# Moving the norm, the gate and the expert choice into the edge loop, and re-dealing the inverse list, the expert weighting and the output of a GNN and mixture-of-experts kernel

## The chip, the cores and the metric

The kernel runs on one core of a Trainium2 chip. The metric is the device time of one execution in microseconds, as the median of several. TensorE is called PE here, VectorE DVE, ScalarE ACT, GpSimd POOL and SyncE SP. Loads of weights into PE's array are shown as PEld.

## What is computed

The reference is a graph layer followed by a mixture-of-experts layer over 6250 nodes of 256 features, with 100000 edges sorted by their target:

```python
x = x + gnn(layernorm(x))                 # per edge: silu(feat_src[src] + feat_dst[dst]), 8 heads,
                                          # softmax over the edges of a target, weighted sum of values
y = layernorm(x)                          # the x2 of the kernel; y is the experts' input
gate_logits = y @ gate_w + gate_b         # 16 experts
topk_vals, topk_idx = top_k(gate_logits, 2)
topk_w = softmax(topk_vals)
h = relu(y @ w1[e] + b1[e]);  expert_out = h @ w2[e] + b2[e]
z = y + sum over the two experts of topk_w * expert_out
out = x + layernorm(z) * gamma + beta
```

## The kernel before, in words

The nodes lie in 53 tiles of 120 (TT, TP), x stays in SBUF as `node_x`. The kernel has these stages, one after the other, and each engine has its own instruction stream, tied to the others by semaphores.

- **Projections** (to about 205 us): the table of source features and values (`sv_table`, rows of 2 KB) and that of target features are written to HBM.
- **The edge loop** (`sum_tiles`, `gather_tiles`, `edge_tiles`, `weigh_tiles`, about 205 to 1404 us): a period for each of the 53 node tiles, each with 16 columns of 128 edges in four chunks. POOL issues 16 gathers of `sv_table` rows a period into a ring of three buffers (L798); a buffer's chunk comes free when PE has summed it three periods later. PE adds the target features and transposes the gathered ones (L957, L962), ACT applies silu (L1256), PE makes scores (L974 to L982), ACT copies them (L1265), DVE finds the running maxima with two scans (L1604, L1606) and the differences (L1611), ACT takes the exponential (L1271), PE transposes it (L991), DVE weighs the values (L1633), PE sums them (L1001) with one-hot matrices that DVE makes (L1618). A tile passes through several periods: what is summed in period k is added to `node_x` in period k + 1, followed by the statistics of the new x2 (L1653 to L1665). PE, ACT and DVE run their streams in the written order, so an instruction that waits holds all behind it.
- **Norm and gate** (`normalize_batch`, `top_two`, 1404 to 1493 us): when the last x2 is known ACT takes the roots, normalizes all 53 tiles into `node_h` (L1370), SP stores them as `y_table`, PE transposes them (L1093), ACT copies (L1381), PE multiplies by the gate's weights (L1101), and DVE finds the two best of 16 per node (L1938 to L1946), all in batches of eight tiles. DVE makes constants for the routing (L1927 to L1933) before its first batch.
- **Routing** (1493 to 1527 us): on DVE, with two rounds on PE, the place of each of the 12500 (node, expert) pairs in lists padded to 128 per expert, 114 tiles (MT) of tokens in all.
- **The inverse list** (1527 to 1586 us): which pair stands at each place, as 106 (S2) matrix products of one-hot matrices. POOL makes the row part (`mark_rows`, L847), DVE the tile part with both digits of the pair's row (`mark_places`, L2022, L2024), in bf16, six slots a batch; PE multiplies (L1126). Then DVE adds beta to `node_x` in one instruction (L2042).
- **The experts** (1604 to 2067 us): for each of the 114 tiles POOL gathers the tokens from `y_table` (L860, four tiles ahead), PE transposes (L1136), ACT copies (L1390), PE applies w1 (L1147), ACT the relu (L1402), PE applies w2 (L1158), DVE adds b2 (L2050), and POOL scatters the rows to `results` in HBM (L866). In POOL's stream the scatter of a tile stands ahead of the gather of a later one. SP loads the weights of an expert when its number changes, into three buffers (L679 to L683), released by PE and by `eout_ready`.
- **The output** (2067 to 2200 us): in nine batches with three pairs of buffers POOL's queue reads both results of each node (L885), DVE does five passes over them (L2060, L2064, L2068, L2079, L2083) and SP stores (L707). A pair of buffers is read into again when its store is complete.

## Time and profile before

| | us |
|---|---|
| median of 3 executions | 2199.65 (2195.62 to 2200.05) |
| the profiled execution | 2201.45 |
| its span, first to last instruction | 2199.6 |
| busy in the span: PE | 1747.3 (79%) |
| DVE | 1098.7 (50%) |
| ACT | 770.7 (35%) |
| POOL | 1316.0 (60%) |
| mean granted PE clock | 0.900 of 2.4 GHz |

Busy times are of the whole span and average over stages that differ much. Times in the text are microseconds from the span's start. A row of a view names the line of the kernel, the engine, the operation, and what is written from what.

### The profile page before, as it was taken

The page shows a single profiled execution, that of the slowest core. Times are in us where ns is not written, and L with a number is a line of the kernel's source. Part 1 is how long each engine was busy: PE and PEld are TensorE (multiplying, and loading weights), DVE is VectorE, ACT ScalarE, POOL GpSimd, SP SyncE. Part 2 cuts the span into 40 slices and gives each one's busy share as a digit, 9 for nine tenths or more (in the row PEclk, how much of TensorE's full clock was granted, in tenths as well). Part 3 has the DMA queues.
Part 4 walks back from the last instruction along what each step waited for, and adds up shares of the span by engine and source line. Part 5 has one row for each costly group of instructions (what it writes and reads, how often), then busy time and mean ns, then how long its engine had stood idle before and what let it go on. Part 6 is the DMA issues. An engine that isn't in the chain of part 4 may idle for free.

```text
span 2199.6 us, 33945 instructions
## 1 busy us (share of the span) xinstructions
PE 1747.3 (79%) x10963; PEld 1274.4 (58%) x10963; DVE 1098.7 (50%) x2238; ACT 770.7 (35%) x1455; POOL 1316.0 (60%) x1345
## 2 busy tenths in 40 slices
PE   5996789898889988889898988682379999899500
PEld 3553456555556655556565655581179888788400
DVE  4462465666656665657565666418721111011298
ACT  2443343434334433334343443440033333333200
POOL 2645777777777777777777776003955544444310
PEclk9998999999999999999999999755589999999855
DMA  9546787877787777887877888221042344755565
GB/s 261 159 134 190 228 235 229 232 222 230 219 232 225 233 226 228 227 236 226 230 230 234 229 237 190 58 66 60 5 161 69 125 138 131 256 190 187 127 160 125
DMA packets 184262, 405.63 MB, mean 184 GB/s; under 512 B 31484, under 2 KB 96236, under 8 KB 184060
## 3 DMA queue, kind: packets, MB, share of 16 engines
q0 software_dynamic: 82992, 266.38, 42.2%
q1 hardware_dynamic: 76710, 93.80, 14.3%
q10 hardware_dynamic: 24486, 44.54, 7.5%
q8 instruction: 36, 0.59, 0.1%
q14 instruction: 38, 0.31, 0.0%
HBM read 353.42 MB, written 54.38 MB: 185 GB/s over the span
## 4 chain that ended last, share of the span: by engine, by line
PE 31%; POOL 29%; DMA 16%; issue 14%; DVE 8%; ACT 1%; SPq 1%; POOLq 0%; DVEq 0%; ACTq 0%
POOL mem L798 25%; DMA mem<-sv_table,idx 9%; PE psum L1147 8%; PE psum L1158 7%; PE psum L1001 5%; PE psum L923 3%; POOL mem L847 2%; PE psum L962 2%; PE psum L1101 2%; DMA mem<-results 2%; DMA mem<-in_w 2%; DMA mem<-y_table,token_rows 2%; PE psum L925 1%; PE psum L957 1%; PE psum L1136 1%
## 5 line engine op out<-in xcount | busy, mean ns | idle before, releaser
L798 POOL DMA_INDIRECT mem<-sv_table,idx x848 | 907.0, 1070 | 263.5 <-issue 252.3
L1001 PE MATMUL psum<-mem 128*120 128x264 f32 x1696 | 438.7, 405 | 1.4 <-DVE mem L1643 1.4
L1256 ACT ACTIVATE mem<-psum 128x1024 f32<-128x1024 f32 x212 | 216.9, 1023 | 547.0 <-PE psum L962 546.5
L1001 PEld LDWEIGHTS psum<-mem 128*120 128x120 f32 x1696 | 313.4, 194 | 61.0 <-issue 1.8
L962 PE MATMUL psum<-ident,mem 128*128 128x128 f32 x1696 | 236.8, 285 | 133.0 <-DMA mem<-sv_table,idx 132.8
L957 PE MATMUL psum<-mem 120*128 120x512 bf16 x1272 | 313.4, 382 | 14.2 <-DVE mem L1597 14.2
L962 PEld LDWEIGHTS psum<-ident,mem 128*128 128x128 f32 x1696 | 199.5, 145 | 203.7 <-DMA mem<-sv_table,idx 182.5
L2050 DVE TENSOR_TENSOR mem<-psum,mem 128x256 f32<-128x256 f32 x114 | 48.4, 425 | 413.9 <-PE psum L1158 413.9
L1633 DVE TENSOR_TENSOR mem<-mem,psum 128x1024 f32<-128x1024 f32 x212 | 244.5, 1215 | 1.8
L866 POOL DMA_INDIRECT results<-mem,result_rows x114 | 112.6, 987 | 204.9 <-DVE mem L2050 169.1
L1147 PE MATMUL psum<-mem 128*128 128x128 f32 x1824 | 227.7, 278 | 7.0 <-DMA mem<-in_w 4.0
L1604 DVE TENSOR_TENSOR_SCAN mem<-mem 128x640 f32<-128x640 bf16 x53 | 79.1, 1493 | 296.9 <-ACT mem L1266 296.9
L1147 PEld LDWEIGHTS psum<-mem 128*128 128x128 f32 x1824 | 216.2, 194 | 10.8 <-DMA mem<-in_w 3.9
L1158 PE MATMUL psum<-mem 128*128 128x256 f32 x912 | 217.5, 382 | 0.0
L957 PEld LDWEIGHTS psum<-mem 120*128 120x128 bf16 x1272 | 120.8, 98 | 148.5 <-DVE mem L1597 14.3
L1402 ACT ACTIVATE mem<-psum,b_of 128x128 f32<-128x128 f32 x456 | 130.1, 369 | 187.9 <-PE psum L1147 187.9
L1158 PEld LDWEIGHTS psum<-mem 128*128 128x128 f32 x912 | 166.1, 192 | 18.2
L1618 DVE TENSOR_TENSOR mem<-iota_bf,rel_col 128x960 f32<-128x960 bf16 x106 | 122.5, 1156 | 97.9 <-PE psum L1001 95.5
L847 POOL TENSOR_SCALAR mem<-iota_f,mem 120x128 bf16<-120x128 f32 x106 | 66.5, 645 | 150.9 <-DVE mem L1998 149.8
L860 POOL DMA_INDIRECT mem<-y_table,token_rows x114 | 124.0, 1088 | 39.8 <-issue 35.5
L1390 ACT COPY mem<-psum 128x256 f32<-128x256 f32 x114 | 42.5, 373 | 208.6 <-PE psum L1136 208.6
L974 PE MATMUL psum<-mem,attn_pad 128*32 128x512 f32 x848 | 103.2, 605 | 4.2 <-issue 3.1
(238 smaller groups left out, 1889.7 us busy)
## 6 DMA issues: line engine op xcount, KB each, us to landing
mem<-in_w SPq DMA_DIRECT2D x78, 512.0 KB, 5.4
mem<-rel_rows ACTq DMA_DIRECT2D x53, 480.0 KB
mem<-sv_table,idx POOLq DMA_INDIRECT x848, 4.2
sv_table<-mem SPq DMA_DIRECT2D x53, 240.0 KB, 2.5
mem<-results POOLq DMA_DIRECT2D x12, 840.0 KB, 10.2
d_table<-mem SPq DMA_DIRECT2D x53, 180.0 KB, 2.1
mem<-d_table ACTq DMA_DIRECT2D x53, 180.0 KB, 6.6
mem<-mask_rows ACTq DMA_DIRECT2D x212, 40.1 KB
```

Source lines behind the costliest of these rows:

```text
L798: pool.indirect_dma_start(ring[b][:, j, 0:2 * D], None, sv_table, bass.IndirectOffsetOnAxis(idx[b][:, j:j + 1], 0)).then_inc(gathered[b][c ...
L860: pool.indirect_dma_start(tok[i % TKB], None, y_table, bass.IndirectOffsetOnAxis(token_rows[:, i:i + 1], 0)).then_inc(tok_loaded[i % TKB], 16)
L866: pool.indirect_dma_start(results, bass.IndirectOffsetOnAxis(result_rows[:, i:i + 1], 0), eout[i % ER], None).then_inc(eout_stored[i % ER] ...
L957: pe.matmul(z[:, kk, :], fdp[q][0:TP, m * D + kk * P:m * D + (kk + 1) * P], relT[q][0:TP, c * EC:(c + 1) * EC], start=(m == 0), stop=False)
L962: ins = pe.matmul(z[:, kk, j * P:(j + 1) * P], ring[b][:, c * J + j, kk * P:(kk + 1) * P], ident[:, :], is_transpose=True, start=False, st ...
L1001: ins = pe.matmul(acc_bank[0:TP, 0:ACC], onehot[:, j, :], ring[b][:, j, D:SLOT], start=(j == 0), stop=(j == TC - 1))
L1147: ins = pe.matmul(bank[2 + b][:, f * P:(f + 1) * P], w1_sb[w][:, k, f * P:(f + 1) * P], tokT[b][:, k, :], start=(k == 0), stop=(k == KB - 1))
L1158: ins = pe.matmul(bank[4 + b][:, 0:D], hidT[b][:, f, :], w2_sb[w][:, f, :], start=(f == 0), stop=(f == FB - 1))
L1256: act.activation(ring[b][:, c * J:(c + 1) * J, 0:D].rearrange("p j (k e) -> p j k e", k=KB), zT[c % 2].rearrange("p k (j e) -> p j k e", j ...
L1402: ins = act.activation(hidT[b][:, f, :], bank[2 + b][:, f * P:(f + 1) * P], ACT.Relu, bias=b1_of[:, f, bass.ds(i, 1)])
L1618: dve.tensor_tensor(onehot[:, a:a + TC // 2, :], iota_bf[:, 0:TP].unsqueeze(1).to_broadcast([P, TC // 2, TP]), rel_col[:, bass.ds(i * TC + ...
L1633: dve.tensor_tensor(v, v, w[:, c, :, 0:H].unsqueeze(3).to_broadcast([P, J, H, FH]), ALU.mult).then_inc(msg_ready, 1)
```

## The change

- **In the edge loop**, per period, for tiles further behind: ACT takes the root of one tile's variance (`take_root_y`), DVE makes scale and shift (`scale_y`), ACT normalizes the tile into `y_buf` and stores it to `y_table` (`normalize_y`, `store_y`), PE transposes it (`turn_y`), ACT copies (`keep_yT`), PE multiplies by the gate's weights (`gate_tile`), ACT copies the 16 logits (`keep_gate`), and DVE adds the bias and finds and keeps the two best (`add_gate`, `top_values`, `top_places`, `keep_top`). After the last real period there are seven more instead of three. The loop's written-out head has eight periods instead of five. The stage of norm and gate after the loop is gone (it moves into the other branch, for graphs with many edges at a node, which does not run here).
- **Inverse list**: in f32, five slots a batch. DVE makes both one-hot matrices of a batch with two broadcast comparisons, POOL multiplies the tile part by the pair's own row number, PE multiplies matrices of 114 columns instead of 228.
- **Experts**: the two weights of a node are stored beside y in `y_table` (rows of 258 values, a DMA from SP in pieces of 8 bytes), so they come with the tokens. DVE picks the weight by the side of the pair, and makes weight x expert output + y (y for the first pair alone); `eout_ready` is given after that.
- **Output**: `got` holds both results of all nodes. SP reads all of them, issued at once, then stores. DVE adds the two, takes the statistics and makes scale and shift, ACT normalizes, POOL multiplies by gamma, DVE adds x + beta, and SP stores; nine batches.

```diff
@@ pool, inverse list
-            def mark_rows(c):
-                ...
-                for s in range(a, z):
-                    ins = pool.tensor_scalar(one_row[c % 3][0:TP, s - a, :], iota_f[0:TP, :], slot_f[0:TP, 0, s:s + 1], None, ALU.is_equal)
+            for c, (a, z) in enumerate(inverse_batches):
+                to = one_tile[c % 3][0:TP, 0:z - a, :]
+                pool.wait_ge(ones_ready, c + 1)
+                pool.tensor_tensor(to, to, own_row[0:TP, a:z].unsqueeze(2).to_broadcast([TP, z - a, MT]),
+                                   ALU.mult).then_inc(ones_weighted, 1)
@@ dve, inverse list, mark_places
+                dve.tensor_tensor(one_row[c % 3][0:TP, 0:m, :], iota_f[0:TP, :].unsqueeze(1).to_broadcast([TP, m, P]),
+                                  slot_f[0:TP, 0, a:z].unsqueeze(2).to_broadcast([TP, m, P]), ALU.is_equal)
+                dve.tensor_tensor(one_tile[c % 3][0:TP, 0:m, :], iota_f[0:TP, 0:MT].unsqueeze(1).to_broadcast([TP, m, MT]),
+                                  slot_f[0:TP, 1, a:z].unsqueeze(2).to_broadcast([TP, m, MT]), ALU.is_equal).then_inc(ones_ready, 1)
@@ pe, edge loop
+                def turn_y(i, k):
+                    pe.wait_ge(y_ready, i + 1)
+                    ...
+                def gate_tile(i, k):
+                    pe.wait_ge(yT_ready, i + 1)
+                    ...
@@             def period(i, k, n):   (pe)
+                        if c == 2 and 6 <= k <= TT + 5:
+                            gate_tile(i - 6, k - 6)
+                        if c == 3 and 5 <= k <= TT + 4:
+                            turn_y(i - 5, k - 5)
@@             def period(i, k, n):   (act)
+                    if 6 <= k <= TT + 5:
+                        keep_yT(i - 6, k - 6)
+                    if k >= 7:
+                        keep_gate(i - 7, k - 7)
                     if real:
                         silu_chunk(i, 0, k)
+                    if 4 <= k <= TT + 3:
+                        take_root_y(i - 4, k - 4)
+                    if 5 <= k <= TT + 4:
+                        await_y(i - 5, k - 5, n(2, -5))
                     if behind:
                         act.wait_ge(diff_done, i)
                         act.activation(Dm, Dm, ACT.Exp).then_inc(exp_done, 1)
                         normalize_h(i - 1, (k - 1) % 2)
+                    if 5 <= k <= TT + 4:
+                        normalize_y(i - 5, k - 5)
...
@@ sp, output
+            for c, (a, z) in enumerate(last_batches):
+                full = min(z, TT - 1)
+                for h in range(2):
+                    at = RB + h * TT * TP
+                    sp.dma_start(got[h][0:TP, a:full, :],
+                                 results[at + a * TP:at + full * TP, :].rearrange("(t p) d -> p t d", p=TP)).then_inc(out_gathered[c // 2], 16)
...
@@ dve, experts, keep_eout
+                dve.tensor_scalar(tok_weight[q][:, 0:1], t[:, D:D + 1], side_of[:, 0, bass.ds(i, 1)], None, ALU.mult).then_inc(tok_weighted, 1)
+                dve.tensor_scalar(t[:, 0:D], t[:, 0:D], side_of[:, 0, bass.ds(i, 1)], None, ALU.mult).then_inc(tok_weighted, 1)
...
                 dve.wait_ge(expert_done, i + 1)
-                dve.tensor_tensor(eout[b], bank[4 + turns(2)[0]][:, 0:D], b2_row[turns(WR)[0]], ALU.add).then_inc(eout_ready, 1)
+                dve.tensor_tensor(eout[b], bank[4 + q][:, 0:D], b2_row[turns(WR)[0]], ALU.add).then_inc(tok_weighted, 1)
+                dve.wait_ge(tok_weighted, i * 4 + 4)
+                dve.scalar_tensor_tensor(out=eout[b], in0=eout[b], scalar=tok_weight[q][:, 1:2], in1=t[:, 0:D],
+                                         op0=ALU.mult, op1=ALU.add).then_inc(eout_ready, 1)
@@ dve, output
+                    link2(dve.tensor_tensor(got[0][0:TP, a:z, :], got[0][0:TP, a:z, :], got[1][0:TP, a:z, :], ALU.add))
...
@@ pool, output
+                pool.wait_ge(out_normed, c + 1)
+                pool.tensor_tensor(got[1][0:TP, a:z, :], got[0][0:TP, a:z, :],
+                                   gamma_sb[0:TP, :].unsqueeze(1).to_broadcast([TP, z - a, D]), ALU.mult).then_inc(out_scaled, 1)
```

## Rows read from the trace of the kernel before

**Rows 1.** Stages: start:end, us, busy us (instructions) by engine, clock, DMA share, GB/s
```profile
300.00:1380.00 1080.00, 963.42 (x6420) 646.53 (x6421) 673.90 (x976) 432.37 (x537) 831.30 (x777) 0.97 0.80 226
1493.00:1531.00 38.00, 6.25 (x22) 3.55 (x22) 33.79 (x62) 0.00 (x0) 12.46 (x18) 0.54 0.05 15
1531.00:1590.00 59.00, 22.33 (x100) 12.05 (x100) 43.71 (x200) 0.00 (x0) 55.30 (x89) 0.50 0.15 51
1604.00:2067.00 463.00, 439.57 (x2964) 401.26 (x2964) 48.44 (x114) 173.77 (x571) 221.57 (x227) 0.98 0.48 156
2067.00:2199.60 132.60, 0.00 (x0) 0.00 (x0) 110.33 (x327) 2.70 (x9) 17.60 (x20) 0.51 0.63 146
```
**Rows 2.** Waits, 300 to 1380 us: who waited for whom, us, times, longest
```profile
POOL mem L798 <- issue: 226.3, 743, 0.3
...
PE psum L962 <- DMA mem<-sv_table,idx: 114.8, 84, 4.2
...
POOL mem L798 <- PE psum L1001: 10.4, 34, 0.3
```
**Rows 3.** Timeline of one period, 763 to 770 us: start, duration, instruction, idle before
```profile
764.02 1.49 DVE L1604 TENSOR_TENSOR_SCAN mem<-mem 128x640 f32<-128x640 bf16 x1 [4.77 <-ACT mem L1266]
764.13 2.14 POOL L798 DMA_INDIRECT mem<-sv_table,idx  x1 [0.30 <-issue]
...
766.43 1.28 ACT L1271 ACT_TABLE_LOAD   x1
...
767.80 0.63 ACT L1271 ACTIVATE mem<-mem 128x512 f32<-128x512 f32 x1
...
768.10 0.95 POOL L798 DMA_INDIRECT mem<-sv_table,idx  x1 [0.30 <-issue]
...
769.14 0.60 PE L991 MATMUL psum<-ident,mem 128*128 128x128 f32 x4
```
**Rows 4.** Timeline of DVE from the loop's end to the first use of the choice
```profile
1405.94 0.17 DVE L1665 COPY mv<-mv_one 120x2 f32<-120x2 f32 x1
...
1409.50 0.29 DVE L1927 TENSOR_TENSOR before_bf<-upper,ident 128x128 bf16<-128x128 f32 x1
...
1412.34 0.07 DVE L1931 MEMSET mem<- 128x16 f32 x1
...
1492.91 1.04 DVE L1959 TENSOR_TENSOR mem<-iota_f,mem 128x848 f32<-128x848 f32 x1
```
**Rows 5.** Groups by line and shape, 1404 to 1493 us: busy us, mean ns, idle before
```profile
L1370 ACT ACTIVATE mem<-node_x,sd,rstd 120x256 f32<-120x256 f32 x53 | 26.7, 589 | 1.2 <-DVE sd L1925 1.2
```
**Rows 6.** Lines L847, L773: count, duration ns min/median/max, first and last start, shape
```profile
L847 POOL TENSOR_SCALAR mem<-iota_f,mem x106: 590/602/1550, 1517.5 to 1584.5; 120x128 bf16<-120x128 f32 x106
...
L773 POOL TENSOR_TENSOR mem<-mem x53: 667/670/1539, 31.5 to 195.3; 120x256 f32<-120x256 f32 x53
```
**Rows 7.** Timeline: around 151, around 1524 and around 1588 us
```profile
151.34 1.44 DVE L1510 TENSOR_TENSOR mem<-mem,base_f 128x896 f32<-128x896 f32 x1
...
1524.16 2.02 PE L1117 MATMUL psum<-mem 16*128 16x114 f32 x8 [25.07 <-DVE mem L2010]
...
1587.94 14.29 DVE L2042 TENSOR_TENSOR node_x<-node_x,beta_sb 120x13568 f32<-120x13568 f32 x1
1588.70 14.44 POOL L860 DMA_INDIRECT mem<-y_table,token_rows  x1 [3.63 <-DVEq L2039]
```
**Rows 8.** Waits, 1606 to 2066 us
```profile
POOL results L866 <- DVE mem L2050: 169.1, 96, 7.9
...
PE psum L1136 <- DMA mem<-y_table,token_rows: 12.3, 14, 1.9
```
**Rows 9.** Groups, 2067 to 2199.6 us; DMA queues, 2060 to 2199: packets, MB, share
```profile
L2060 DVE SCALAR_TENSOR_TENSOR mem<-mem,top_w 120x256 f32<-120x256 f32 x53 | 21.8, 480 | 19.0 <-DMA mem<-results 19.0
...
q0 software_dynamic: 3824, 13.20, 42.8%
q1 hardware_dynamic: 6395, 6.40, 17.6%
```

449 lines of the change are left out of this document (262 added, 187 removed).

## Prediction, made before the changed kernel had run

> **What bounds the kernel now.** I read the busy time by stage first: it gives each stage its length and its busiest engine. The edge loop (300 to 1380 us) has PE busy for 963.4 of 1080 us and POOL for 831.3; the experts (1604 to 2067) have PE busy for 439.6 of 463; the output (2067 to 2199.6) has DVE busy for 110.3 of 132.6 with PE silent; routing and the inverse list lie between, with the clock at half (0.50 to 0.54) [rows 1]. Then the waits say who is late in the loop. POOL's queue waits for nothing but its own issue, 226.3 us in pieces of 0.3; what it is said to wait for on PE (10.4 us in 34 pieces) has the same 0.3 us each. PE waits 114.8 us for gathered rows [rows 2]. So POOL sets the pace of the loop: 777 gathers in 1080 us are 1.39 us each, 22.2 us for the 16 of a period. PE's 116.6 idle us, over 777 / 16 = 48.6 periods, are 2.4 us a period. Third, the timeline of one period and of the stage's end shows what stands in line around the new instructions.
>
> **Part 1, norm, gate and two best go into the loop.** Today the last x2 of the loop is known at 1405.9 and the comparison that uses the chosen experts starts at 1492.9: 87.0 us [rows 4]. In between ACT spends 26.7 us on 53 normalizations [rows 5], and it, PE and DVE hand over batch by batch. This goes. What stays is the chain of the last tile: a root (0.3), two small DVE steps (0.4), a normalization (0.6), two transposes (0.5 at the lower clock), copy (0.4), four gate instructions (0.8), copy (0.25) and five small DVE steps (1.1), 4.4 us, and half as much again for the tiles just ahead of it in the same queues and the hand-overs: about 8 us. The constants of L1927 to L1931, which now hide under the gate, come onto the path: 1409.5 to 1412.4 [rows 4], 2.9 us, and two steps of 106 elements for own_row, 0.4, and 0.4 of gaps: 3.7 us. The part gives 87.0 - 8 - 3.7 = **75 us** (bounds 70 to 79).
>
> **Part 2, what the loop pays.** A period gets about nine small DVE instructions for one removed (+1.3 us), on ACT a table load with a root, a normalization, two copies and a store (+3.3), on PE two transposes and four gate instructions (+0.7; two expert-stage transposes take 0.4). DVE and ACT have the room: 673.9 and 432.4 of 1080 us busy [rows 1]. Two places matter.
>
> *The exponential.* In the period shown the table for it is loaded at 766.43 in 1.28 us, it starts at 767.80, and PE transposes its result at 769.14 without having waited [rows 3]. Now the root comes ahead of it, with its own load: 1.28 + 0.25 later, in full, for the load of today ends only just as the differences arrive. PE therefore waits about 0.9 us, because 0.6 us of spare time stood between the exponential's end (768.43) and PE. With its 0.7 us of new work PE needs 1.6 us more per period and has 2.4: POOL stays the bound, at nothing, with 0.8 us of cover left. Queued behind that wait on PE are the sums that free the gather buffers, but POOL runs nearly a period behind what they permit. In DVE's queue the new steps delay the weighing by 0.7 us and eat idle time ahead of the next scan.
> The Trainium skill (ScalarE: Activation LUTs, What ACT_TABLE_LOAD costs) prices a switch at 1283 ns and about 1380 ns of drain. The trace agrees with the first figure; between load and exponential it shows no such drain in 766.43 to 767.80. By the page's full price PE's wait would be 1.4 us longer and the slack of 2.4 us overdrawn; this is a rival below.
>
> *POOL's interruptions.* A gather that starts beside the scans takes 2.14 us [rows 3]. With 0.95 us and 0.3 of issue 16 gathers would last 20.0 us, so interruptions cost 2.2 us of a period, against some 7.9 us of DVE instructions with two SBUF inputs or at double rate. The new ones of that sort last 0.4 to 0.5 us: +0.12 us a period, **+6 us** over 53 (bounds 0 and 53 x 0.35 = 19; no gain, as nothing leaves POOL).
>
> **Part 3, the inverse list.** Routing (38 us [rows 1]) stays; the copy of the weights, 0.2 us, lies in DVE's wait for PE. Their store in pieces of 8 bytes has some 90 us until POOL asks for it; no row shows its like, and with its cover gone it could cost up to 20 us, for the range alone. Today the lists run from 1526.8 to 1586.2, 59.4 us, bound by POOL's 106 comparisons of 602 ns (median) [rows 6]. After: 21.2 batches, each with two DVE instructions of 640 and 570 elements, at 14293 / 13568 = 1.05 ns an element and 0.16 us to start, 1.6 us, and one POOL product of 570. A POOL product of 256 takes 0.67 us [rows 6]. With 0.1 to 0.5 us of that fixed the 570 take 0.9 to 1.4 us; I take 1.3, since the two-input form reads twice. Do the two overlap? Beside DVE instructions with two inputs a comparison went to 1550 ns from 602 [rows 6]; L2042 kept a token gather for 14.44 us; and DVE's L1510 took 1.44 us for 896 elements beside a POOL product, where 1.10 would do [rows 7]. So they take turns, and a batch costs 1.6 + 1.2 = 2.8 us, 59 us in all, plus 1 to fill. PE must keep up in f32: 8 f32 instructions of L1117 end within 2.0 us [rows 7], so a product (two instructions) takes 0.5 us at 1.2 GHz and 106 take 53 us, under DVE and POOL. The forecast is **+1 us** (from -6, where PE sets it, to +7, with POOL at 1.4 and gaps). The addition of beta with the first token gather behind it, 14.4 us [rows 7], is untouched.
> The Trainium skill (SBUF — State Buffer, the two separate sides) states this rule against the change: the pair of ports shared by the two engines is an exclusive lock when DVE has two SBUF inputs and GpSimd reads SBUF. The rows above agree. Without the lock this stage would be PE's or DVE's.
>
> **Part 4, weights and y at the experts.** DVE gets four more steps a tile, 1.2 us, in a tile of about 4 us in which it is busy 0.42; room enough. But the last one, 0.45 us and 0.1 of hand-over, stands between the result and its store. POOL waits for that result, 169.1 us in all, and has the next token gather queued behind it; PE waits 12.3 us for tokens in 14 places [rows 8]. Each of these can grow by up to 0.55 us, 7.7 us, and weight loads freed by the same signal start 0.55 us later. Most of the 114 tiles do not wait at all. I take **+5 us** (0 to 15).
>
> **Part 5, the output.** Today DVE has five passes over 53 tiles; one is 21.8 us [rows 9], and reads wait until buffers are stored. After: two additions at 1.05 ns an element are 0.54 us a tile, statistics, aggregates and reciprocals 110.3 - 4 x 21.8 = 23.1 us as before: 52 us of DVE; ACT 53 x 0.59 = 31 us; POOL 53 tiles at 0.52 to 0.67, 28 to 35 us. Additions and products take turns: 29 + 32 = 61 us with the 23 of statistics beside them. No engine is the bound then. The transfers are: 13.2 MB read took 42.8% and 6.4 MB written 17.6% of this 139 us window, 59.5 and 24.5 us of all 16 engines [rows 9], 84 us that nothing removes. All reads now stand ahead of all writes in SP's queue, so the last batch lands about 62 us after the start and then needs 1.9 + 2.4 + 0.6 on DVE, 0.7 for the root, 4.1 on ACT, 4 to 4.7 on POOL, 1.9 on DVE, and its store, 16 + 5 us: about 83, beside the 84. With 2 us to start and 2 to land: 88 us for 132.6, **-44 us** (-50 to -35).
>
> **Sum.** -75 + 6 + 1 + 5 - 44 = -107 us. The profiled execution took 2201.45 us (a span of 2199.6 and 1.85 around it): 2094.5. It stands 1.8 us above the median of 2199.65, so against that: **2092 us**. Bounds added up one way: 2199.65 - 79 + 0 - 6 + 0 - 50 = 2065; the other: 2199.65 - 70 + 19 + 7 + 15 - 35 = 2136. Not all fall together; the forecast's own range is 2070 to 2120.
>
> **Rivals.**
> *PE takes over the loop* (0.14). The slack is exceeded: the switches of tables cost more than the load, or the 2.4 us lie where the new wait can't use them (an exponential that is late because its gathers were late). For it: of the slack only 0.8 us is left, and it is a mean. Against: PE's waits come at all four chunks and POOL never waits for PE. With none of the slack usable the whole 1.6 us come on top (+85); with about half of it, 0.9 us x 53 = +48, which I take: **2140 us**.
> *The lists run in parallel* (0.12). Lock or not, PE is granted 2.4 GHz, its 106 products take half, and DVE's 21.2 x 1.6 = 34 us are the bound: 60 - 34 = 26 us better, **2066 us**. For it: dense f32 work on PE. Against: the rows on turns above.
> *The output stays bound by engines* (0.08). POOL at 0.67 us a tile that never overlaps DVE's work of 52 us, and 16 of tail: 103 us for 88, **2107 us**.
> *Slower than before* (0.03). The order in which ACT waits for DVE's scale and for PE's transposes inside the loop makes a ring through three engines, so each period waits for hand-overs. It decides from the point where new waits exceed PE's slack of 2.4 us by 107 / 53 = 2.0 us, 4.4 us a period; at 5 us of waits it is 2199.65 + 53 x 0.6 = **2231 us**. Against: every new step uses a result of the period before.
> *The forecast* holds 0.58; 0.05 is for what I don't see.
>
> **How the numbers follow.** The likeliest is the forecast, 2092 us. The range for 8 in 10 is 2060 to 2135: it takes in the quick lists and the output rival and leaves most of PE's takeover and the slow case out. A difference under 0.2% (4.4 us) could not be told from no change; no case but a chance sum lies there: 0.01. Slower 0.03, faster 0.96.
>
> **What would show it.** Right: gathers still wait for issue alone, at 1.39 to 1.41 us each; the chosen experts are compared within 13 us of the last x2; in the lists DVE and POOL busy add up to about the stage; the output is near 88 us with the DMA share above 0.9. Wrong: POOL waits for PE's sums by more than 0.3 us a time; PE waits for the exponential by over 1 us; PE's clock at 1.0 in the lists; expert tiles longer than today; a gap of transfers in the output.

## The result

The changed kernel took 2084.42 us (median of 4; 2076.33 to 2086.93), the kernel before 2199.85 on the same chip: a ratio of 0.9472 (95% interval 0.9448 to 0.9496), 115 us less. 2092 with a range of 2060 to 2135 had been forecast. The total came within 8 us, but two of its terms missed by over 16 us, in opposite directions. By stage, in the profiled executions (spans of 2199.6 and 2081.2 us):

| stage | before | after | difference | forecast |
|---|---|---|---|---|
| start to first gather | 202.7 | 205.0 | +2.3 | 0 |
| first to last gather of the loop | 1165.0 | 1147.2 | -17.8 | +6 |
| last gather to the first comparison of the chosen experts | 125.2 | 54.4 | -70.8 | -75 |
| routing | 34.0 | 33.6 | -0.4 | 0 |
| inverse list | 59.3 | 51.2 | -8.1 | +1 |
| list to first token tile on PE | 18.8 | 18.7 | -0.1 | 0 |
| experts | 461.3 | 465.2 | +3.9 | +5 |
| output | 133.3 | 105.9 | -27.4 | -44 |

The stages of the kernel after, with the columns of [rows 1]:

```profile
300.00:1380.00 1080.00, 984.31 (x6784) 672.83 (x6781) 717.10 (x1324) 556.46 (x788) 815.29 (x778) 0.98 0.82 233
1440.20:1491.50 51.30, 39.13 (x212) 35.33 (x212) 49.57 (x45) 0.00 (x0) 34.51 (x22) 0.74 0.21 70
1510.00:1975.30 465.30, 437.71 (x2964) 398.53 (x2964) 175.11 (x570) 174.13 (x571) 221.34 (x226) 0.99 0.50 155
1975.30:2081.20 105.90, 0.00 (x0) 0.00 (x0) 62.05 (x142) 29.45 (x62) 30.76 (x10) 0.50 0.84 183
```

In the loop PE and ACT do more than before (984 for 963 us, 556 for 432), POOL is busy for less (815.29 for 831.30) with one gather more: the gathers themselves became shorter, though nothing was taken from POOL. In the lists the rows of POOL and DVE add up to 84 us in 51, where the forecast wanted about the stage; the section on the list shows that these rows contain time in which one engine waits for the other. The output has DMA engines at 0.84, not the 0.9 that the forecast wanted.

The waits from 300 to 1380 us, against [rows 2]:

```profile
POOL mem L823 <- issue: 231.5, 759, 0.3
PE psum L974 <- DMA mem<-sv_table,idx: 40.1, 33, 3.4
PE psum L1003 <- ACT mem L1342: 25.7, 35, 4.7
POOL mem L823 <- PE psum L1013: 5.8, 19, 0.3
```

POOL still waits for its own issue alone. PE's wait for gathered rows fell from 114.8 to 40.1 us, and it now waits for the exponential (L1342) 35 times.

One period, against [rows 3]:

```profile
739.41 0.95 POOL L823 DMA_INDIRECT mem<-sv_table,idx  x1 [0.30 <-issue]
...
740.63 1.55 DVE L1691 TENSOR_TENSOR_SCAN mem<-mem 128x640 f32<-128x640 bf16 x1 [4.85 <-ACT mem L1329]
740.66 0.95 POOL L823 DMA_INDIRECT mem<-sv_table,idx  x1 [0.30 <-issue]
...
743.15 1.28 ACT L1289 ACT_TABLE_LOAD   x1
...
744.76 1.28 ACT L1342 ACT_TABLE_LOAD   x1
...
746.05 0.63 ACT L1342 ACTIVATE mem<-mem 128x512 f32<-128x512 f32 x1
...
746.73 0.44 PE L1003 MATMUL psum<-ident,mem 128*128 128x128 f32 x2 [0.71 <-ACT mem L1342]
```

The root (L1289) with its table stands ahead of the exponential's, as forecast, and PE waits 0.71 us here. The exponential starts at 746.05, 0.01 us after its load has ended: the drain of about 1380 ns that the Trainium skill (ScalarE: Activation LUTs, What ACT_TABLE_LOAD costs) adds to a switch is not in these rows either. And the gather that starts 0.03 us after the scan takes 0.95 us, where the one of [rows 3], 0.11 us after it, took 2.14. The section on the loop comes back to this.

The end of the loop on DVE, against [rows 4]:

```profile
1390.92 0.42 DVE L1740 TENSOR_TENSOR node_x<-node_x,mem 120x256 f32<-120x256 f32 x1
...
1392.34 0.17 DVE L1750 BATCH_NORM_AGGREGATE mv_pair<-stats 120x2 f32<-120x6 f32 x1
...
1400.17 0.15 DVE L1779 CAST choice<-top_at_one 10x2 f32<-10x2 uint32 x1
1402.93 0.29 DVE L2077 TENSOR_TENSOR before_bf<-upper,ident 128x128 bf16<-128x128 f32 x1 [2.61 <-issue]
...
1404.79 1.47 DVE L2082 MEMSET mem<- 128x1696 f32 x1 [0.42 <-DVE mem L2081]
...
1406.58 2.11 DVE L2087 TENSOR_TENSOR mem<-iota_f,choice 128x848 f32<-128x848 f32 x2
```

The output on DVE, POOL and SP's queue:

```profile
1986.15 0.69 DVE L2192 TENSOR_TENSOR mem<-mem 120x512 f32<-120x512 f32 x1 [12.58 <-DMA mem<-results]
1987.83 1.19 DVE L2192 TENSOR_TENSOR mem<-mem 120x1024 f32<-120x1024 f32 x1
2000.99 1.76 DVE L2192 TENSOR_TENSOR mem<-mem 120x1536 f32<-120x1536 f32 x1 [9.88 <-DMA mem<-results]
...
2036.17 4.16 DVE L2192 TENSOR_TENSOR mem<-mem 120x1792 f32<-120x1792 f32 x1 [3.57 <-DMA mem<-results]
...
2053.32 2.02 DVE L2192 TENSOR_TENSOR mem<-mem 120x1792 f32<-120x1792 f32 x1
...
2062.84 7.88 POOL L901 TENSOR_TENSOR mem<-mem,gamma_sb 120x1792 f32<-120x1792 f32 x2 [3.69 <-ACT mem L1495]
2066.84 7.69 DVE L2208 TENSOR_TENSOR mem<-mem,node_x 120x1792 f32<-120x1792 f32 x2 [5.31 <-POOL mem L901]
2074.93 1.78 SPq L737 DMA_DIRECT2D out<-mem  x1
```

DVE waits at the first batch, and then at every second: one semaphore (a counter that the transfers raise and DVE waits on) stands for the reads of two batches. When the last rows landed is not in DVE's waits, as DVE came late to them, but in the rate of the DMA engines, here from 2030 to 2050 us in 40 pieces of half a microsecond:

```profile
GB/s 178 219 203 184 186 182 225 193 184 184 217 199 186 184 227 197 182 186 221 182 186 213 213 184 209 324 358 358 365 358 365 360 363 365 344 360 361 369 354 362
```

Reads go at about 195 GB/s and stores at 360; the last read has landed at about 2042.5, 67.2 us after the stage's start. DVE starts on its last batch at 2053.32, 10.8 us later, and from there to the end it is 27.9 us: 105.9 in all.

### The profile page after: what moved, and what is told of

The parts are those of the page before. It is cut to its first block, busy times and chain, and to the rows that moved or that the text cites. A ratio compares the mean times of both kernels' runs of the same rounds, so it can differ in the third digit from the quotient of the medians.

```text
span 2081.2 us, 35470 instructions
## 1 busy us (share of the span) xinstructions
PE 1713.1 (82%) x11069; PEld 1256.9 (60%) x11069; DVE 1201.9 (58%) x2543; ACT 886.1 (43%) x1711; POOL 1279.7 (61%) x1250
## 4 chain that ended last, share of the span: by engine, by line
PE 43%; POOL 15%; issue 13%; DMA 11%; DVE 9%; ACT 3%; SPq 3%; ACTq 1%; POOLq 0%; DVEq 0%
POOL mem L823 14%; PE psum L1013 9%; PE psum L1178 8%; PE psum L1189 7%; DMA mem<-sv_table,idx 6%; PE psum L969 5%; PE psum L974 4%; PE psum L936 3%; PE psum L986 2%; SPq L727 2%; DMA mem<-y_table,token_rows 2%; DMA mem<-in_w 2%; DVE mem L2152 2%; ACT L1289 1%; PE psum L938 1%
## 5 line engine op out<-in xcount | busy, mean ns | idle before, releaser
L823 POOL DMA_INDIRECT mem<-sv_table,idx x848 | 889.0, 1048 | 264.8 <-issue 258.4
L1013 PE MATMUL psum<-mem 128*120 128x264 f32 x1696 | 421.3, 392 | 0.8 <-DVE mem L1730 0.8
L969 PE MATMUL psum<-mem 120*128 120x512 bf16 x1272 | 318.9, 387 | 18.1 <-DVE mem L1684 18.1
L1013 PEld LDWEIGHTS psum<-mem 128*120 128x120 f32 x1696 | 298.4, 186 | 53.2 <-issue 1.0
L974 PE MATMUL psum<-ident,mem 128*128 128x128 f32 x1696 | 229.4, 279 | 55.2 <-DMA mem<-sv_table,idx 55.2
L889 POOL DMA_INDIRECT results<-mem,result_rows x114 | 112.7, 989 | 208.4 <-DVE mem L2183 163.2
L969 PEld LDWEIGHTS psum<-mem 120*128 120x128 bf16 x1272 | 121.4, 99 | 153.9 <-DVE mem L1684 18.2
L1328 ACT COPY mem<-psum 128x512 f32<-128x512 f32 x53 | 31.1, 586 | 190.2 <-PE psum L994 190.2
## 6 DMA issues: line engine op xcount, KB each, us to landing
mem<-mask_rows ACTq DMA_DIRECT2D x212, 40.1 KB
```

The lines of the kernel that those rows point to most:

```text
L823: pool.indirect_dma_start(ring[b][:, j, 0:2 * D], None, sv_table, bass.IndirectOffsetOnAxis(idx[b][:, j:j + 1], 0)).then_inc(gathered[b][c ...
L969: pe.matmul(z[:, kk, :], fdp[q][0:TP, m * D + kk * P:m * D + (kk + 1) * P], relT[q][0:TP, c * EC:(c + 1) * EC], start=(m == 0), stop=False)
L974: ins = pe.matmul(z[:, kk, j * P:(j + 1) * P], ring[b][:, c * J + j, kk * P:(kk + 1) * P], ident[:, :], is_transpose=True, start=False, st ...
L1013: ins = pe.matmul(acc_bank[0:TP, 0:ACC], onehot[:, j, :], ring[b][:, j, D:SLOT], start=(j == 0), stop=(j == TC - 1))
```

## Experiments on the loop

Times of the runs below are on several chips, where the kernel before took 2200.26 to 2206.03 us (medians), so runs are compared by their ratio to the kernel before on the same chip.

From the starts and durations of all gathers and scans in the two traces I took a law to be tested. Let p be the time from the start of a gather to the start of the first scan; gathers follow each other at 1.25 us. For p from 0 to 1.20 the next gather lasts p + 1.00 us in place of 0.95: it starts beside the scan and gets on only when the scan ends. From p = 1.21 the next gather is in first, lasts 0.95, and it is the scan that takes 1.53 to 1.56 for 1.49. In the kernel before, 22 of 52 scans lay at 1.0 to 1.2, the worst place, and none past it; after, 5 did, 22 lay at 0 to 0.4 and 17 at 1.21 or more, 16 of which cost nothing. The gathers beside the first scan that took over 1.46 us were lengthened by 37.4 us in all before and by 12.1 after (these are the "us lost" below; with the shorter ones it is 42 and 18). All 848 gathers fell from 907.0 to 889.0 us: of the 25 us won beside the first scan 7 went elsewhere, and the rest is the 18 us. To test it, the first scan of each period of the kernel before was to be moved, with nothing else changed. The first two runs were still expected from a coarser form of the law (harmful from 0.3 to 1.1, harmless beside a gather's start); p + 1.00 stands first in the expectation of the third.

**A copy of zeros ahead of the scan.**

```diff
                    dve.wait_ge(score_kept, i + 1)
+                    dve.memset(b1_of.rearrange("p k i -> p (k i)")[:, 0:288], 0.0)
```

> The kernel before, with one added DVE fill of 288 scratch elements (about 0.30 us) between the arrival of the scores and the first scan of each period; nothing else differs. It asks why the gathers of the loop ran faster in the changed kernel (889 us of POOL for 848 against 907). Theory of the phase: a scan that starts 0.3 to 1.1 us after a gather's start holds back the next gather, one that starts beside a gather's start holds back none; before, 22 of the 52 first scans start 1.0 to 1.2 us behind a gather. A shift of 0.3 us takes these out of the harmful stretch and brings others in: the gathers beside the first scan lose about 23 us instead of 37, and the loop gets 14 us shorter (5 to 30). Rival, the pace has another cause (the instructions added on ACT and PE, or the longer written-out head): gathers as before within 3 us, time within 4 us of before. Rival, the chain is what counts: 53 x 0.3 = 16 us longer.

Measured: 2209.87 us, ratio 1.0034 (1.0012 to 1.0056); the stretch of gathers 1177.2 us, 50.4 us lost beside the first scan. The sign was missed. One place in its rows:

```profile
698.88 0.95 POOL L798 DMA_INDIRECT mem<-sv_table,idx  x1 [0.30 <-issue]
699.91 0.30 DVE L1603 MEMSET b_of<- 128x288 f32 x1 [5.90 <-ACT mem L1266]
700.12 1.43 DVE L1605 TENSOR_TENSOR_SCAN mem<-mem 128x640 f32<-128x640 bf16 x1
700.13 2.17 POOL L798 DMA_INDIRECT mem<-sv_table,idx  x1 [0.30 <-issue]
```

The scan starts 1.24 us after a gather, past the bound, and yet the next gather takes 2.17. The scan's row behind a memset shows 1.43 us for 1.49; if it starts 0.06 us late, p is 1.18, and p + 1.00 fits. But another 21 gathers started 0.07 to 0.12 us ahead of the scan's row, while the memset ran, where by the law a gather is in first, and took 2.26 to 2.30 us each, 28 us more in all. Without these 28 the run would have lost 22 us beside the first scan, not 50.

**The same with two memsets, about 0.6 us.**

```diff
+                    dve.memset(b1_of.rearrange("p k i -> p (k i)")[:, :], 0.0)
+                    dve.memset(spare_row[:, :], 0.0)
```

> The kernel before, with two added DVE fills (456 and 114 scratch elements, about 0.60 us) ahead of the first scan. Theory of the phase: the 22 scans at 1.0 to 1.2 us come to lie about 0.4 us behind the following gather's start, at the cheap end of the harmful stretch (0.6 us each), those at 0.6 to 1.0 leave it, those at 0.2 to 0.6 stay in it: about 30 us lost instead of 37, 7 us shorter (15 shorter to 5 longer), so less gained than by 0.3 us. Rivals: as before within 4 us if the phase does not matter; 53 x 0.6 = 32 us longer if the chain through the scans sets the period.

Measured: 2186.53 us, ratio 0.9917 (0.9885 to 0.9949); in the profiled execution, the slowest of seven (2200.02), the stretch is 1158.9 and 27.1 us are lost beside the first scan. More work on DVE made the kernel 17 us faster, for 7 forecast and 15 at most. Its longer memset didn't keep POOL out:

```profile
1195.92 0.44 DVE L1603 MEMSET b_of<- 128x456 f32 x1 [4.80 <-ACT mem L1266]
1196.00 0.95 POOL L798 DMA_INDIRECT mem<-sv_table,idx  x1 [0.30 <-issue]
1196.33 0.15 DVE L1604 MEMSET spare_row<- 128x114 f32 x1
```

All 26 gathers that started inside this memset, more than 0.08 us ahead of the scan, took 0.95 us. So a memset isn't to be counted as a scan, and what held the 21 gathers of the run before stays open. As neither run moved the scan alone for certain, I took an instruction that reads one input and writes six values.

**One bn_stats ahead of the scan, kernel before.**

```diff
+                    dve.bn_stats(b1_of.rearrange("p k i -> p (k i)")[0:TP, 0:6], iota_f[0:TP, 0:128])
```

> The kernel before, with one bn_stats of 128 values (one SBUF input, output of 6 values into scratch) ahead of the first scan of each period on DVE: the scan starts about 0.2 to 0.3 us later, and what delays it reads one input alone, so it should not hold POOL itself, as the memset of the earlier run did. Theory of the phase: a gather of POOL lasts p + 1.00 us when the scan started p us after the start of the gather ahead of it, up to p = 1.2; from there the next gather is in first and loses nothing. In the kernel before 22 of 52 scans start at p = 1.0 to 1.2, so most of them move past 1.2: gathers lengthened beside the first scan fall from 37 us to about 15, and the time goes to about 2182 us (2172 to 2192; ratio 0.991). Rival (what is lost depends on how long the scans last, not on when they start): the lengthened gathers stay at 37 us and the time at 2200 (ratio 1.000 to 1.002). Rival (anything on DVE ahead of the scan costs its own length): 53 x 0.25 = 13 us more, ratio 1.006.

Measured: 2188.87 us, ratio 0.9914 (0.9881 to 0.9947). The group of the gathers between 300 and 1380 us (count, busy us, mean ns, idle time before them and what ended it), first of the kernel before, then of this one:

```profile
L798 POOL DMA_INDIRECT mem<-sv_table,idx x777 | 833.2, 1072 | 236.7 <-issue 226.3 <-PE psum L1001 10.4
```

```profile
L798 POOL DMA_INDIRECT mem<-sv_table,idx x776 | 815.4, 1051 | 236.4 <-issue 228.2 <-PE psum L1001 8.2
```

As many gathers, 18 us less; the idle time ahead of them is the same. The loss beside the first scan fell from 37.4 to 21.0 us and the stretch from 1165.0 to 1147.4, which is the kernel after's. An instruction of 0.29 us in each period, which computes nothing, gives what the change gave by accident. Both rivals (length alone; own length of what stands ahead) fall. A gather that started while the bn_stats ran, and ahead of the scan's start, took 0.95 us every time.

**Two of them.** 

> The same with two such bn_stats, a shift of about 0.5 us. Theory of the phase: the scans of p = 1.0 to 1.2 move to 1.5 to 1.7, which is p = 0.25 to 0.45 of the gather that follows (a pitch of 1.25), and cost it 0.3 to 0.5 us each instead of 1.1: 22 x 0.7 = 15 us less than before, while scans that now lie at 0.5 to 0.7 move to 1.0 to 1.2 and lose more (about 8 of them, +4 us): about 2190 us, ratio 0.995 (0.990 to 1.001), no better than the smaller shift. Rival (length of the scans alone): 1.000 to 1.002. Rival (own length of what stands ahead): +26 us, 1.012.

Measured: 2183.87 us, ratio 0.9889 (0.9861 to 0.9918), stretch 1151.8, 20.7 us lost beside the first scan. No worse than one, though the forecast (0.995, at least 0.990) had it 8 us behind: shifting every scan by the same amount is too simple, since the gathers move too once they are shorter.

**The same bn_stats in the kernel after.** 

> The kernel after, with the one bn_stats of 128 values ahead of the first scan of each period that saved 17 to 19 us in the kernel before. Theory of the phase (a gather lasts p + 1.00 us, p being the scan's start after the gather ahead of it, and nothing is lost past p = 1.21): in the kernel after only 5 of 51 scans lie at 1.0 to 1.2, 18 lie at 0 to 0.2 and 17 just past 1.21. A shift of 0.25 us moves the 18 to a loss larger by about 0.25 each, the 17 to a start 0.2 to 0.4 after the next gather, a loss of 0.25 to 0.45 each, and frees the 5 of 1.1 each: +4.5 + 6 - 5.5 = +5 us in gathers, so the same edit gives nothing here: ratio 0.9472 + 0.002 = 0.949 (0.946 to 0.953). Rival (the bn_stats helps for another reason, such as a scan that waits less, so it helps here too): -17 us, ratio 0.9395.

Measured: 2080.45 us, ratio 0.9449 (0.9406 to 0.9491), just under the 0.946 to 0.953 forecast and not to be told from the kernel after; stretch 1145.5 for 1147.2. The gain of 18 us doesn't come a second time, as the theory of the phase has it and the rival doesn't. But the scans did not spread as forecast: 45 of 52 now lie at 0 to 0.4, and only 6.3 us are lost beside them. The shifted histogram is wrong as a forecast; the price by p holds.

**Without the root's table in the loop**, kernel after, y being scaled by the variance itself instead of its root:

```diff
-                    act.activation(y_sd[q][0:TP, :], mv_pair[q][0:TP, 1:2], ACT.Sqrt, bias=epsc[0:TP, 0:1]).then_inc(y_root_ready, 1)
+                    act.activation(y_sd[q][0:TP, :], mv_pair[q][0:TP, 1:2], ACT.Identity, bias=epsc[0:TP, 0:1]).then_inc(y_root_ready, 1)
```

> The changed kernel with the root of the variance inside the loop left out (variance + eps is taken in its place by an operation that needs no table), so the third table load of each period and the reload are gone; y is scaled wrongly. Measures what the table costs. My theory: PE's waits for the exponential (25.7 us in 35 places) vanish and its waits for gathered rows grow by as much (40 to about 65 us), since POOL sets the pace; time of the loop unchanged but for the phase of scans against gathers (plus or minus 12 us). Rival, PE or ACT has become the bound of the loop in the changed kernel: the loop gets shorter by 25 us or more, and POOL's gathers stay at 889 us with less idle time between them.

Measured: 2085.85 us, ratio 0.9474 (0.9430 to 0.9517), the same as after. Its waits from 300 to 1380 us:

```profile
PE psum L1003 <- ACT mem L1342: 5.2, 11, 0.5
```

PE's wait for the exponential went from 25.7 to 5.2 us, so the second table load is what it waits for. Its wait for gathered rows grew from 40.1 to 57.9 in exchange, and POOL waits for its own issue as before (225.5 us in pieces of 0.3): PE had the room and isn't the bound of the loop. But the equal totals are in part chance. In the profiled execution the stretch of gathers is 12.7 us longer (1159.9 for 1147.2) and the experts' stage 8.1 us shorter (457.1 for 465.2), whose input is scaled wrongly in this run. And 23 scans lie at 1.0 to 1.2, as 22 did in the kernel before, for 5 with the root in place. So the root's table is the likely part of the change that moved the scans; one execution does not show it.

How the loop falls, in one profiled execution of each kernel (p in us, rounded to 0.01, 1.20 not counted; lost: lengthening of the gathers over 1.46 us beside the first scan):

| kernel | scans at p 1.0 to 1.2 | lost, us | 848 gathers, us | first to last gather, us |
|---|---|---|---|---|
| before | 22 | 37.4 | 907.0 | 1165.0 |
| before, one bn_stats | 8 | 21.0 | 889.4 | 1147.4 |
| before, two | 5 | 20.7 | 893.7 | 1151.8 |
| after | 5 | 12.1 | 889.0 | 1147.2 |
| after, one bn_stats | 2 | 6.3 | 884.8 | 1145.5 |
| after, without the root's table | 23 | 30.6 | 901.7 | 1159.9 |
| after, product on ACT (below) | 8 | 18.8 | 892.1 | 1153.6 |
| after, semaphore per batch (below) | 9 | 16.1 | 893.9 | 1152.0 |
| after, without POOL's product in the output (below) | 5 | 13.1 | 889.3 | 1147.6 |
| after, both (below) | 14 | 25.3 | 898.6 | 1156.9 |
| both, tapered batches (below) | 4 | 18.2 | 895.8 | 1154.1 |
| both and one bn_stats (below) | 1 | 6.1 | 887.4 | 1145.5 |

Five of these have the loop of the kernel after, unchanged to the instruction, and range from 1147.6 to 1156.9 where after has 1147.2. Executions of one kernel differ as much (2076.33 to 2086.93 us for the kernel after), so this may be chance from execution to execution as well as an effect of the edit. A single comparison of loops under 10 us therefore shows nothing of the edit; 17 us, in the medians too, does.

## Experiment on the inverse list

The rows of the kernel after beside [rows 6]:

```profile
1460.23 0.81 DVE L2150 TENSOR_TENSOR mem<-iota_f,mem 120x640 f32<-120x640 f32 x1
1460.39 1.65 POOL L873 TENSOR_TENSOR mem<-mem 120x570 f32<-120x570 f32 x1 [0.69 <-DVE mem L2152]
1460.97 1.68 DVE L2152 TENSOR_TENSOR mem<-iota_f,mem 120x570 f32<-120x570 f32 x1
1462.57 0.81 DVE L2150 TENSOR_TENSOR mem<-iota_f,mem 120x640 f32<-120x640 f32 x1
```

POOL's product is first held by DVE's L2150, then holds L2152: a batch is 2.34 us, 0.74 for one comparison, and 1.60 for the other with the product's hold in it. To price the turns, the product was given to ACT:

```diff
-                pool.tensor_tensor(to, to, own_row[0:TP, a:z].unsqueeze(2).to_broadcast([TP, z - a, MT]),
-                                   ALU.mult).then_inc(ones_weighted, 1)
+                for s in range(a, z):
+                    to = one_tile[c % 3][0:TP, s - a, :]
+                    ins = act.activation(to, to, ACT.Identity, scale=own_row[0:TP, s:s + 1])
+                ins.then_inc(ones_weighted, 1)
```

> The changed kernel with the product by the pair's row number made by ACT (one instruction a slot) instead of POOL; the result is the same. In the changed kernel a batch of five slots takes 2.34 us, in which DVE's second comparison lasts 1.68 us beside POOL's product and 0.74 alone. Theory: the two take turns at a shared port, 1.5 us of DVE and 0.85 of POOL; with POOL gone the batch is bound by DVE, 1.55 us (or by ACT, 5 x 0.25), so the stage falls from 51 to about 35 us and the time by 16 us (12 to 18). Rival, PE sets the pace of this stage (106 f32 products at the clock it is granted, 0.25 to 0.5 us each): the stage stays within 4 us of 51 and DVE's comparisons just wait for PE.

Measured: 2070.85 us, ratio 0.9394 (0.9350 to 0.9439), 17 us less than the kernel after by ratio; the lists take 36.8 us for 51.2, though in the profiled execution, the slowest of four (2081.34), a longer loop and longer experts take most of it back. From its trace, the stage (columns as in [rows 1]) and DVE's two groups (line and shape, count, busy us, mean ns, idle before):

```profile
1446.70:1483.50 36.80, 31.26 (x212) 27.86 (x212) 30.62 (x44) 30.86 (x106) 0.00 (x0) 0.88 0.28 97
```

```profile
L2151 DVE TENSOR_TENSOR mem<-iota_f,mem 120x640 f32<-120x640 f32 x21 | 17.3, 823 | 3.2 <-PE psum L1152 2.8
L2153 DVE TENSOR_TENSOR mem<-iota_f,mem 120x570 f32<-120x570 f32 x21 | 15.7, 746 | 0.0
```

The second comparison takes 746 ns alone; beside POOL's product its 21 take 1637 on average. So the product keeps the ports for about 0.9 us, and that, 21 times, is the 19 us by which DVE was held, of which 14.4 show in the stage. This is the Trainium skill's exclusive lock (SBUF — State Buffer, Who interferes with whom), and the trace agrees, with one thing to mind: the hold is not the row's whole duration. L873 shows 1.65 us, of which it waits 0.65 for L2150 itself.

## Experiments on the output

**A semaphore for each batch of reads.**

```diff
-                                 results[...]).then_inc(out_gathered[c // 2], 16)
+                                 results[...]).then_inc(out_gathered[c], 16)
...
-                    dve.wait_ge(out_gathered[c // 2], 16 * 4)
+                    dve.wait_ge(out_gathered[c], 16 * (4 if z == TT else 2) + (32 * len(range(c - 5, TT, SB)) if c >= 5 else 0))
```

> The kernel after, with a semaphore for each batch of the output's reads in place of one for two batches. Theory (DVE waited for batches that had landed, since it waits for both of a pair; later it runs behind its landings): DVE starts at the first landing, its waits ahead of the second, fourth, sixth and eighth batch go, and the output takes 88 to 95 us instead of 105.9: 2084 - 14 = 2070 us (2064 to 2076), ratio 0.941. After the last landing there are at most 32 us instead of 45. Rival (DVE and POOL taking turns over the same ports are the bound, so an earlier start is spent in waiting for POOL): 101 to 106 us, 2080 to 2084. Rival (the transfers set the end): the share of the DMA engines is the same and the reads take 59 us, the end is not before 84 + 4 us.

Measured: 2078.19 us, ratio 0.9431 (0.9413 to 0.9450); the output takes 96.7 us for 105.9 in the profiled execution, 9 less where 11 to 18 were forecast.

```profile
1983.20 0.69 DVE L2192 TENSOR_TENSOR mem<-mem 120x512 f32<-120x512 f32 x1 [7.53 <-DMA mem<-results]
...
2020.64 4.96 DVE L2192 TENSOR_TENSOR mem<-mem 120x1792 f32<-120x1792 f32 x1 [1.74 <-DMA mem<-results]
...
2046.34 2.02 DVE L2192 TENSOR_TENSOR mem<-mem 120x1792 f32<-120x1792 f32 x1
...
2059.86 7.70 DVE L2208 TENSOR_TENSOR mem<-mem,node_x 120x1792 f32<-120x1792 f32 x2 [5.31 <-POOL mem L901]
```

DVE's waits for reads fall from 32.6 us in 4 places to 20.2 in 6; POOL still holds it now and then (4.96 at 2020.64 for 2.02). The last batch is begun at 2046.34, 1.3 us after its reads landed (2045.0, by the same rate) instead of 10.8: that is the 9 us. The theory of the pairs holds for its part; that the output was to take 88 to 95 us fails, since the chain behind the last batch stays 27.8 us.

**Without POOL's product by gamma**, which is left out of the result:

```diff
-                pool.wait_ge(out_normed, c + 1)
-                pool.tensor_tensor(got[1][0:TP, a:z, :], got[0][0:TP, a:z, :],
-                                   gamma_sb[0:TP, :].unsqueeze(1).to_broadcast([TP, z - a, D]), ALU.mult).then_inc(out_scaled, 1)
```

> The kernel after without POOL's product by gamma in the output (DVE adds x + beta to what ACT has normalized, so gamma is left out of the result). It prices the turns that DVE and POOL take. Theory (the additions of DVE wait for POOL's product and the last product stands in the chain): the first addition of a batch of 7 falls from 4.2 to about 2.0 us, the last one from 5.8 to 1.9, and 4 us of the last product go: the output takes 92 to 96 us instead of 105.9, ratio 0.942. Rival (the pair wait alone is the loss, POOL is hidden but for the last product): 101 us, ratio 0.945. Both waits gone would be seen only with the run above.

Measured: 2071.01 us, ratio 0.9388 (0.9371 to 0.9405); the output takes 97.5 us, just over the 92 to 96 forecast. By ratio the gain over the kernel after is 18 us for the 11 forecast, and the output of the profiled execution, the slowest of four (2075.89), shows 8 of them; where the others lie is not known. After's busy times of the stage stand above; here:

```profile
1977.00:2074.20 97.20, 0.00 (x0) 0.00 (x0) 54.92 (x142) 29.41 (x62) 0.00 (x0) 0.51 0.94 199
```

The same 142 instructions of DVE take 54.9 us for 62.1: the product costs DVE 7.1 us of waiting. What it gives shows behind the last batch: 19.5 us for 27.9. The stage falls into three pieces, in each profiled execution (us):

| kernel | start to last landing | to the last batch's first addition | to the end | output |
|---|---|---|---|---|
| after | 67.2 | 10.8 | 27.9 | 105.9 |
| semaphore per batch | 67.6 | 1.3 | 27.8 | 96.7 |
| without the product | 69.9 | 8.1 | 19.5 | 97.5 |
| both edits of below | 66.4 | 2.2 | 27.8 | 96.4 |
| these with tapered batches | 64 | 10.5 | 20.3 | 94.7 |

The pairs are the second column, the product with its turns the third; both verdicts rest on one column each, of one execution.

## Together

**Both edits that keep the result** (semaphore per batch, product of the lists on ACT). 

> The kernel after with both edits that helped alone: a semaphore for each batch of the output's reads, and the list's product on ACT, one instruction a slot. They lie in different stages, so their gains add up: -14.5 us for the lists and -9 us for the output (96.7 us in the run alone, for 105.9), 2084 - 23 = 2061 us (2054 to 2068), ratio 0.9355. Rival (the start of the output finds other work of the experts, which ACT's changed phase moves): at most half of it.

Measured: 2071.14 us, ratio 0.9402 (0.9361 to 0.9444). The stages did as they should (lists 36.9, output 96.4 us); the loop, untouched, took 1156.9 for 1147.2 and ate nearly half of it. The forecast of 2061 failed on a term that it didn't have.

**With tapered batches** of 3, 5, 7, 8, 8, 7, 6, 5 and 4 tiles. 

> As the run before it, with the output's batches of 3, 5, 7, 8, 8, 7, 6, 5, 4 tiles for 2, 4, 6, 6, 7, 7, 7, 7, 7. In the run with a semaphore for each batch DVE is never idle from 2028.8 on, and after its last batch of 7 there are 20 us of ACT, POOL, DVE and the store for that batch and the one before. Theory (that chain goes with the size of the last two batches): last product 2.3 us for 4.0, last additions 1.2 + 1.5 for 2.0 + 3.8, ACT's last two 5.3 for 8.2, and the last store shorter: about 7 us less than the run before it, ratio 0.9325 (0.930 to 0.935). Rival (the pace of the DVE, 1.1 us a tile, sets the end, and the tail shrinks by nothing): the same time as the run before it.

Measured: 2075.39 us, ratio 0.9425 (0.9386 to 0.9464); output 94.7 us, 1.7 less, not 7. By the last row of the table the chain behind the last batch shrank by 7.5 us, as forecast, but DVE comes to that batch 8.3 us later after the landing, since larger batches stand ahead of it and POOL's longer products hold it: the theory had the chain right and left the queue out, and the rival (the pace of DVE) holds for the sum.

**Both edits and the bn_stats.** If the lost 10 us are the phase, the shift must give them back. 

> The kernel with both edits (batch semaphores, list product on ACT) and the one bn_stats ahead of the first scan. Identical code of the loop had gathers from first to last start of 1147 us in the kernel after and of 1157 us with both edits, and 14 of 49 first scans at p = 1.0 to 1.2 there for 5 in the kernel after. Theory (the loop's length goes with how the scans fall against the gathers, and an edit elsewhere tips it): the bn_stats draws the scans to p = 0 to 0.2 as it did in the kernel after (37 of 52), the lengthening of gathers beside the first scan falls from 25 to about 7 us, the gathers' stretch is 1142 to 1148 us, and the gains of the three add up: 2084 - 14 - 9 - 3 = 2058 us (2052 to 2064), ratio 0.934 (0.932 to 0.937). Rival (the 10 us in the loop were noise of single executions that no edit steers): the median stays at that of the run with both edits, 2071 us, ratio 0.940.

Measured: 2057.70 us (2055.45 to 2059.18), ratio 0.9350 (0.9326 to 0.9373), beside 0.9472 for the change alone. The loop, the lists and the output in its trace:

```profile
300.00:1380.00 1080.00, 983.87 (x6789) 672.74 (x6788) 726.41 (x1377) 556.96 (x790) 813.69 (x778) 0.98 0.82 233
1438.80:1475.90 37.10, 31.62 (x212) 28.14 (x212) 30.52 (x45) 30.73 (x106) 0.00 (x0) 0.88 0.29 96
1958.20:2056.90 98.70, 0.00 (x0) 0.00 (x0) 65.15 (x142) 29.47 (x62) 33.10 (x9) 0.51 0.92 196
```

The stretch of gathers is 1145.5 us, and 41 of 52 scans lie at 0 to 0.4. This version beats both kernels, by 27 us the changed one. That the phase took 10 us of the run with both edits is supported by it, since 11 us by ratio lie between the two with one instruction of difference; but their intervals (0.9361 to 0.9444, 0.9326 to 0.9373) just overlap, on different chips. 0.935 is also what the two edits were to reach by their gains alone. Whether an edit behind the loop moves the phase inside it, or each execution falls as it does, stays open.

## Why the prediction was right, and where it wasn't

- **What bounds the loop: right.** POOL waits for its issue alone, 0.3 us a time. Of PE's slack 0.8 us a period were to be left of 2.4, and 40.1 / 48.6 = 0.8 are, partly by luck: its new work is 20.9 us or 0.4 a period for the 0.7 of the sum, its wait for the exponential 0.7 us a time (25.7 / 35) for 0.9 and 0.5 a period, and 29.8 us (0.6 a period) are ten waits that the profile calls issue, of which no run tells the cause. The rival of PE taking over is out, as is the ring of handoffs.
- **POOL's interruptions: wrong in sign, 24 us.** The step priced the new DVE instructions (+0.12 us a period) and took the old interruptions as given. What an interruption costs depends on where in the gather's 1.25 us it begins. [Rows 3] has nearly the worst case, 2.14 us, which I read as the normal one; had I listed gather durations against the scan's start, I would have seen 22 of 52 scans there and known that this term may fall. Its lower bound of 0 ("as nothing leaves POOL") was false: 17 us are in it, as the bn_stats shows in the kernel before. Gathers follow each other at 1147.2 / 848 = 1.35 us now, under the 1.39 to 1.41 that were to be the sign of being right.
- **Norm and gate out of the way: right, 4 us too much.** From the last x2 to the comparison it was to be 12 us, and is 1406.58 - 1392.34 = 14.2. The chain of the last tiles took 7.8 of the 8; the constants 3.7. Missed were the 2.6 us before the constants, marked as issue at 1402.93; no run tells what DVE does in them. Of what comes onto the path I had counted the instructions but not the gap ahead of them. So 87.0 became 14.2, 72.8 us for 75; the other 2 us are a longer way from the last gather to the last x2 (40.1 for 38.2).
- **Inverse list: +1 forecast, -8 measured, outside its bound of -6.** The mechanism (turns on the ports) was right. The size was off: DVE's two comparisons took 1.55 us alone as forecast (1.6), the product 0.9 us of hold instead of 1.2. 21 batches of 2.34 for 2.8 are 10 us. PE, granted 0.74 of 2.4 GHz over the stage, stayed under DVE and POOL (39.1 us busy of 51.3). The rival of parallel lists needed 34 us; it is what the product on ACT gives (36.8).
- **Experts: right.** +3.9 for +5, and the two waits that were named moved by little: POOL's for the result is 163.2 us for 169.1, PE's for tokens 16.6 for 12.3. The store of the weights in pieces of 8 bytes, which had been given up to 20 us at worst, cost nothing that shows: from the list to the first token tile it is 18.7 us for 18.8.

```profile
POOL results L889 <- DVE mem L2183: 163.2, 92, 7.3
...
PE psum L1167 <- DMA mem<-y_table,token_rows: 16.6, 18, 1.6
```

- **Output: -44 forecast, -27 measured, outside its bound.** The step had 62 us to the last landing and 21 behind it, 83, under the 88 of the transfers. Measured are 67.2, then 10.8 in which DVE isn't there yet, then 27.9. The landing is later because SP's queue reads at 195 GB/s (before, 13.2 MB in 59.5 us were 222), though reads and stores together need the 84 us of [rows 9] nearly to the letter (66 and 18 for 59.5 and 24.5). The 10.8 are the pairs: I had `c // 2` in the diff before me and did not cost it. The chain grew by 7 us because it was summed for one batch with nothing else in hand: ACT normalizes 14 tiles in a row, POOL multiplies two batches (7.88), and DVE's addition for the batch ahead of the last is held by POOL's last product (5.76 of the 7.69). The rival "stays bound by engines" (103 us) comes nearest by its number; what decides is that chain and not the sum of POOL and DVE.

Of the 107 forecast, the errors were -24 (loop), -9 (lists) and -1 (experts) against +17 (output), +4 (gate) and +2 (start): a total that came out right by more than its terms deserved.

## What to carry to other kernels

When a POOL that issues gathers is the bound and DVE runs long two-input instructions beside it, plot each gather's duration against the start of the DVE instruction in the gather's own pitch before pricing anything: the cost is a saw-tooth, a shift of 0.2 us can be worth 1% of the kernel, and a change elsewhere in the period can move it. For a stage with all reads issued at once, sum the work of the engines that is still unfinished at the last landing, not one batch's chain, and look at how many transfers each semaphore stands for. And what an instruction costs beside another engine on the shared ports is its hold, which its own row, with the waiting in it, overstates.

## What the runs showed of the hardware

- A gather that starts while a DVE scan with two SBUF inputs runs ends about 0.75 us after the scan does: it lasts p + 1.00 us, within 0.02, for all 52 of the kernel before (p of 0 to 1.15) and 36 of the kernel after (to 1.21). With the gather first (16 of the kernel after, p of 1.21 to 1.25) it lasts 0.95, and the scan is 0.04 to 0.07 us longer. At p = 1.21 0.01 us decides over 1.2 us.
- 21 gathers that started in a DVE memset of 288 f32 elements, 0.07 to 0.12 us ahead of a scan, took 2.26 to 2.30 us; 26 that started in one of 456 elements, more than 0.08 us ahead of the scan, took 0.95. In a bn_stats of 128, ahead of the scan, none was lengthened.
- A POOL product of two inputs took 3.95 to 4.13 us for 1792 elements and 1.65 for 570 beside DVE's comparisons, of which it held DVE for 0.9.
- The output's reads from HBM into SBUF ran at about 195 GB/s and its stores at about 360, both in packets of about 1 KB on the same 16 engines, whose busy share was 1.01 and 1.02 in these stretches.
